# DLRM tower on one core: ScalarE's work ordered by piece, the third layer's result moved to the other bank, the last tile's first layer split in halves, and two groups to a PSUM copy in the first tile

**Profile.** The page is one execution under the profiler, slowest core; times in us unless marked ns, Lnnn a source line. Parts: engine busy times, 40 slices in busy tenths (PEclk is TensorE's granted clock), DMA queues, the critical chain, the costliest instruction groups (busy, mean ns, idle before and its releaser), DMA issues.

```text
span 120.3 us, 3890 instructions
## 1 busy us (share of the span) xinstructions
PE 104.9 (87%) x1616; PEld 91.7 (76%) x1616; DVE 72.2 (60%) x208; ACT 66.1 (55%) x196; POOL 70.3 (58%) x77
## 2 busy tenths in 40 slices
PE   4949995905999999999998699989999899967992
PEld 4936783704788888899886699969998799847990
DVE  0099625989668998920198935784557935680111
ACT  7535214069429959395399744683727935572102
POOL 6777777778787777777677776777775000000000
PEclk9996899995599999999999999999999999999999
DMA  2999999999983219957121221212212000000000
GB/s 55 213 280 246 233 234 230 215 254 220 247 202 89 64 45 297 312 100 290 46 71 52 50 64 48 65 50 55 60 44 68 11 0 8 5 0 0 5 0 1
DMA packets 5264, 13.62 MB, mean 113 GB/s; under 512 B 1855, under 2 KB 2495, under 8 KB 4618
## 3 DMA queue, kind: packets, MB, share of 16 engines
q1 hardware_dynamic: 3070, 8.90, 29.6%
q0 software_dynamic: 2176, 4.46, 15.5%
HBM read 13.36 MB, written 0.00 MB: 111 GB/s over the span
## 4 chain that ended last, share of the span: by engine, by line
PE 64%; DMA 16%; ACT 9%; SPq 4%; issue 3%; DVE 3%; ACTq 0%
PE dots_ps L495 20%; PE acc_ps L466 19%; DMA dots<-in_pick_tables 16%; PE dots_ps L579 7%; ACT dots L185 5%; PE turn_ps L560 5%; PE acc_ps L495 3%; PE acc_ps L472 3%; DVE dots L185 3%; SPq L208 3%; PE turn_ps L466 3%; PE dots_ps L472 1%; ACT y_sb L369 1%; PE acc_ps L477 1%; SPq L213 1%
## 5 line engine op out<-in xcount | busy, mean ns | idle before, releaser
L290 POOL DMA_INDIRECT raw<-in_table,rows_sb x64 | 64.5, 1008 | 19.5 <-issue 19.5
L185 DVE COPY dots<-dots_ps 32x48 f32<-32x48 f32 (+1 forms) x128 | 27.1, 212 | 14.0 <-PE dots_ps L579 11.9
L495 PE MATMUL dots_ps<-onehot,tab_hi 125*128 125x512 f32 (+1 forms) x80 | 30.1, 419 | 3.3 <-ACT tab_hi L377 1.9
L322 DVE TENSOR_SCALAR onehot<-pick_ids_sb,pick_rows_sb 125x1024 fp32r<-125x1024 int16 x36 | 26.0, 761 | 7.4 <-PE dots_ps L495 4.3
L185 ACT COPY dots<-dots_ps 32x48 f32<-32x48 f32 (+1 forms) x128 | 24.6, 192 | 6.7 <-PE dots_ps L579 5.1
L495 PE MATMUL dots_ps<-onehot,tab_lo 125*128 125x512 f32 (+1 forms) x80 | 27.6, 384 | 0.0
L466 PE MATMUL acc_ps<-dots,tab 128*128 128x128 f32 x196 | 23.6, 278 | 2.7 <-ACT y_sb L369 1.5
L466 PEld LDWEIGHTS acc_ps<-dots,tab 128*128 128x128 f32 x196 | 22.4, 192 | 3.3 <-issue 2.0
L495 PEld LDWEIGHTS dots_ps<-onehot,tab_hi 125*128 125x128 f32 x80 | 16.8, 212 | 7.2 <-ACT tab_hi L377 3.7
L495 PEld LDWEIGHTS dots_ps<-onehot,tab_lo 125*128 125x128 f32 x80 | 15.9, 198 | 2.6
L377 ACT CAST tab_hi<-tab 125x1024 fp32r<-125x1024 f32 x8 | 8.1, 1047 | 14.5 <-DMA tab<-in_pick_tables 9.1
(11 more groups left out here) (40 smaller groups left out, 73.7 us busy)
## 6 DMA issues: line engine op xcount, KB each, us to landing
tab<-in_pick_tables SPq DMA_DIRECT2D x3, 896.0 KB
pick_ids_sb<-in_pick_ids SPq DMA_DIRECT2D x5, 256.0 KB, 13.3
raw<-in_table,rows_sb POOLq DMA_INDIRECT x64, 3.1
tab<-in_w SPq DMA_DIRECT2D x1, 1024.0 KB, 5.4
tab<-in_pick_tables SPq DMA_DIRECT2D x2, 448.0 KB
dots<-in_pick_tables SPq DMA_DIRECT2D x1, 896.0 KB
tab<-in_w SPq DMA_DIRECT2D x1, 768.0 KB, 5.2
w_sb<-in_w SPq DMA_DIRECT2D x1, 512.0 KB, 6.1
```

The costliest lines, as they stand in the source:

```text
L185: last = engine_copy(dst, src)
L290: pool.indirect_dma_start(raw[:, g % RAW_RING, k, :], None, table, bass.IndirectOffsetOnAxis(rows_sb[:, at:at + 1], 0)).then_inc(last_raw_ ...
L322: nc.vector.tensor_scalar(onehot[0:PICK_K, at % ONEHOT_RING, :], pair_ids(n), pick_rows_sb[0:PICK_K, c:c + 1], None, ALU.is_equal).then_in ...
L495: return nc.tensor.matmul(pair_ps(p, s0)[:, i, s0:s1], part[0:PICK_K, p % TABLE_RING, i, EMBED * c:EMBED * (c + 1)], onehot[0:PICK_K, (p * ...
```

**Old kernel.**

- time, median of 3 runs: 121.81 us (120.93 to 121.91)
- profiled execution: 122.1 us, its span 120.3 us
- TensorE, VectorE, ScalarE, GpSimd busy: 104.9, 72.2, 66.1, 70.3 us
- mean granted TensorE clock: 0.957 of full speed
- warm-up products (line 491): 28 instructions, 1.69 to 7.29 us
- first pair's products: 9.15 to about 18.2 us
- tables of pairs 1 and 2 landed, first casts: 17.48 and 25.02 us
- products of the last pair, first half of the samples: 51.61 to 55.45 us
- pace of the gathers on GpSimd: one gather per 1.25 to 1.7 us from 3.28 us on, never held by a semaphore
- last group turned by TensorE (t15): 102.85 us
- TensorE waits for y_sb (line 369) before line 466: 1.5 us in 3 waits, longest 0.7 us

**Reference program.**

```python
e = jnp.stack([tbl_0[ids[:, 0]], ..., tbl_26[ids[:, 26]]], axis=1)      # 512 x 27 x 128
dot = jnp.einsum('bnd,bmd->bnm', e, e)
z = dot.reshape(512, 27 * 27)[:, idx]                                  # the 351 pairs i < j
h = jnp.concatenate([z, dense_ctx], axis=1)
h = jnp.maximum(h @ W_top1 + b_top1, 0.0)
h = jnp.maximum(h @ W_top2 + b_top2, 0.0)
y = h @ W_top3
```

**Patch.** OUT_ORDER names ScalarE's pieces one by one: a (cast the two tables of a pair), q (the distance), p (the last one-hot), o (the pair's result out of PSUM), so that the cast of pair 2 stands behind the last one-hot of pair 1 and the copies of t0 and t1. TensorE's warm-up has 22 products instead of 14. The third layer writes bank 1 of acc_ps instead of bank 0, and the wait for its copy moves from the next tile's first product to its third chunk. For the last tile, chunks 2 and 3 of layer 1 come ahead of the third layer of tile 2, chunks 0 and 1 behind it, and layer 2 adds in the order 2, 3, 0, 1. In the first tile one copy takes the same columns of two groups (two banks), so that a pair of groups leaves in 8 copies on each engine instead of 16, after the second group's products.

```diff
@@ -43,9 +43,9 @@
 
 
 PE_ORDER = """p0 t0 p1 t1 h1 t2 p2 t3 h2 p3 t4 h3 t5 p4 t6 r4 t7 d0 d1 s4 d2 d3 t8 d4 u0 d5 v0 t9 d6 x0 d7 y0
-             t10 d8 u1 t11 d9 v1 t12 d10 x1 d11 y1 t13 d12 u2 t14 d13 v2 t15 d14 d15 x2 y2 z3""".split()
-OUT_ORDER = """p0 p1 t0 h1 t1 p2 t2 h2 t3 p3 h3 t4 p4 h4 t5 r4 t6 t7 d0 d1 s4 d2 d3 t8 d4 u0 d5 v0 t9 d6 x0 d7 y0
-             t10 d8 u1 t11 d9 v1 t12 d10 x1 d11 y1 t13 d12 u2 t14 d13 v2 t15 d14 d15 x2 y2 z3""".split()
+             t10 d8 u1 t11 d9 v1 t12 d10 x1 d11 y1 t13 d12 u2 t14 d13 v2 t15 d14 d15 x2 z3 y2 w3""".split()
+OUT_ORDER = """p0 a1 p1 t0 t1 a2 o0 q2 t2 o1 p2 a3 q3 t3 o2 p3 a4 q4 t4 t5 o3 p4 r4 t6 t7 d0 d1 s4 d2 d3 t8 d4 u0 d5 v0 t9 d6 x0 d7 y0
+             t10 d8 u1 t11 d9 v1 t12 d10 x1 d11 y1 t13 d12 u2 t14 d13 v2 t15 d14 d15 x2 z3 y2 w3""".split()
 
 TURNS_AMONG_PICKS = 8
 PAIRS = PICKS // 2
@@ -156,13 +156,13 @@
         FIRST_FETCHES = 2
         WIDE_AT = 128 * (FETCHES - FIRST_FETCHES)
         DOTS_OUTS = SET // 2
-        kinds = {"p": "pick", "h": "pick_second", "r": "last_pick_near", "s": "last_pick_far", "t": "turn", "d": "dots", "u": "layer1_first", "v": "layer1_second",
-                 "x": "layer2", "y": "layer3", "z": "last_tile"}
+        kinds = {"a": "tables_ahead", "o": "pick_out", "q": "distance", "p": "pick", "h": "pick_second", "r": "last_pick_near", "s": "last_pick_far", "t": "turn", "d": "dots", "u": "layer1_first", "v": "layer1_second",
+                 "x": "layer2", "y": "layer3", "z": "last_tile_first", "w": "last_tile_rest"}
         pe_order, out_order = ([(kinds[x[0]], int(x[1:])) for x in order] for order in (PE_ORDER, OUT_ORDER))
 
         def last_h1_ps(m):
 
-            return (acc_ps, turn_ps)[m // 2][:, m % 2, 0:TILE]
+            return dots_ps[:, 2 + m, 0:TILE] if m < 2 else turn_ps[:, m - 2, 0:TILE]
 
         def turn_out(engine_copy, g, bank):
 
@@ -178,6 +178,14 @@
         def dots_out(engine_copy, g, samples, out):
 
             tile, at = g // GROUPS_PER_TILE, SETS * (g % GROUPS_PER_TILE)
+            if tile == 0:
+                for s in samples if g % 2 == 1 else ():
+                    for c, (j0, j1) in enumerate(QUAD_COLS):
+                        src = dots_ps[QUAD * s:QUAD * (s + 1), g - 1:g + 1, 0:SETS * FEATURES].rearrange("p b (q j) -> p j b q", j=FEATURES)[:, j0:j1]
+                        dst = dots[QUAD * c:QUAD * (c + 1), 0:j1 - j0, 0, s, at - SETS:at + SETS].rearrange("p t (b q) -> p t b q", b=2)
+                        last = engine_copy(dst, src)
+                    last.then_inc(out, 2)
+                return
             for s in samples:
                 for c, (j0, j1) in enumerate(QUAD_COLS):
                     src = dots_ps[QUAD * s:QUAD * (s + 1), g % 4, 0:SETS * FEATURES].rearrange("p (q j) -> p j q", j=FEATURES)[:, j0:j1, :]
@@ -350,11 +358,13 @@
                         dve.wait_ge(layer3_done, n)
                     dve.wait_ge(layer2_b, n + 1)
                     dve_relu(h2[:, 1, :], acc_ps[:, 1, 0:TILE], b2_sb[:, 1:2]).then_inc(h2_b, 1)
-                elif kind == "last_tile":
+                elif kind == "last_tile_first":
                     dve.wait_ge(layer2_b, n)
-                    for i, m in enumerate((1, 3)):
-                        dve.wait_ge(layer1_b, n + 1 + i)
-                        dve_relu(h1[:, m, :], last_h1_ps(m), b1_sb[:, m:m + 1]).then_inc(h1_b, 1)
+                    dve.wait_ge(layer1_b, n + 1)
+                    dve_relu(h1[:, 3, :], last_h1_ps(3), b1_sb[:, 3:4]).then_inc(h1_b, 1)
+                elif kind == "last_tile_rest":
+                    dve.wait_ge(layer1_b, n + 2)
+                    dve_relu(h1[:, 1, :], last_h1_ps(1), b1_sb[:, 1:2]).then_inc(h1_b, 1)
                     dve.wait_ge(layer3_done, n)
                     dve.wait_ge(layer2_b, n + 1)
                     dve_relu(h2[:, 1, :], dots_ps[:, 1, 0:TILE], b2_sb[:, 1:2]).then_inc(h2_b, 1)
@@ -367,7 +377,7 @@
             def y_out_of_psum(n):
                 act.wait_ge(layer3_done, n + 1)
                 nc.scalar.copy(y_sb[:, n * TILE:(n + 1) * TILE].rearrange("p (q s) -> p s q", s=SET),
-                               acc_ps[0:1, 0, 0:TILE].rearrange("p (s q) -> p s q", s=SET)).then_inc(y_ready, 1)
+                               acc_ps[0:1, 1, 0:TILE].rearrange("p (s q) -> p s q", s=SET)).then_inc(y_ready, 1)
 
             def high_half(n):
                 p = n // 2
@@ -404,15 +414,15 @@
                         high_half(0)
                         high_half(1)
                         id_distance(1)
-                    if n + 1 < PAIRS:
-                        high_half(2 * n + 2)
-                        high_half(2 * n + 3)
-                    if n >= 1:
+                    else:
                         last_onehot(n)
-                elif kind == "pick_second":
-                    pick_out_of_psum(n - 1)
-                    if n + 1 < PAIRS:
-                        id_distance(n + 1)
+                elif kind == "tables_ahead":
+                    high_half(2 * n)
+                    high_half(2 * n + 1)
+                elif kind == "pick_out":
+                    pick_out_of_psum(n)
+                elif kind == "distance":
+                    id_distance(n)
                 elif kind == "last_pick_near":
                     act.wait_ge(near_picked, 1)
                     pair_out(nc.scalar.copy, n, 0, BATCH // 2).then_inc(pick_out, 1)
@@ -448,11 +458,13 @@
                     act_relu(h2[:, 0, :], acc_ps[:, 0, 0:TILE], b2_sb[:, 0:1]).then_inc(h2_a, 1)
                 elif kind == "layer3":
                     y_out_of_psum(n)
-                elif kind == "last_tile":
+                elif kind == "last_tile_first":
                     act.wait_ge(layer2_b, n)
-                    for i, m in enumerate((0, 2)):
-                        act.wait_ge(layer1_a, n + 1 + i)
-                        act_relu(h1[:, m, :], last_h1_ps(m), b1_sb[:, m:m + 1]).then_inc(h1_a, 1)
+                    act.wait_ge(layer1_a, n + 1)
+                    act_relu(h1[:, 2, :], last_h1_ps(2), b1_sb[:, 2:3]).then_inc(h1_a, 1)
+                elif kind == "last_tile_rest":
+                    act.wait_ge(layer1_a, n + 2)
+                    act_relu(h1[:, 0, :], last_h1_ps(0), b1_sb[:, 0:1]).then_inc(h1_a, 1)
                     act.wait_ge(layer3_done, n)
                     act.wait_ge(layer2_a, n + 1)
                     act_relu(h2[:, 0, :], dots_ps[:, 0, 0:TILE], b2_sb[:, 0:1]).then_inc(h2_a, 1)
@@ -467,23 +479,24 @@
                                             start=t == 0, stop=t == STEPS - 1)
                 return last
 
-            def layer2(k, m, out):
-
-                return nc.tensor.matmul(out, w2_sb[:, k, 128 * m:128 * (m + 1)], h1[:, k, :], start=k == 0, stop=k == CHUNKS1 - 1)
+            def layer2(i, k, m, out):
+
+                return nc.tensor.matmul(out, w2_sb[:, k, 128 * m:128 * (m + 1)], h1[:, k, :], start=i == 0, stop=i == CHUNKS1 - 1)
 
             def layer3(n):
+                if n >= 1:
+                    pe.wait_ge(y_ready, n)
+                if n < TILES - 1:
+                    pe.wait_ge(h2_b, n + 1)
                 for k in range(CHUNKS2):
                     pe.wait_ge((h2_a, h2_b)[k], n + 1)
-                    last = nc.tensor.matmul(acc_ps[0:1, 0, 0:TILE], w3_sb[:, k:k + 1], h2[:, k, :], start=k == 0, stop=k == CHUNKS2 - 1)
+                    last = nc.tensor.matmul(acc_ps[0:1, 1, 0:TILE], w3_sb[:, k:k + 1], h2[:, k, :], start=k == 0, stop=k == CHUNKS2 - 1)
                 last.then_inc(layer3_done, 1)
 
             def tile_dots_out(n):
 
                 pe.wait_ge(dots_out_act, DOTS_OUTS * GROUPS_PER_TILE * (n + 1))
                 pe.wait_ge(dots_out_dve, DOTS_OUTS * GROUPS_PER_TILE * (n + 1))
-                if n >= 1:
-                    pe.wait_ge(y_ready, n)
-                    pe.wait_ge(h2_b, n)
 
             def keep_warm(products):
 
@@ -529,7 +542,7 @@
                 return last
 
             pe.wait_ge(ident_ready, 2)
-            keep_warm(14)
+            keep_warm(22)
             for kind, n in pe_order:
                 if kind == "pick":
                     if n >= 2:
@@ -571,8 +584,9 @@
                     pe.wait_ge(turn_out_a, n + 1)
                     pe.wait_ge(turn_out_b, n + 1)
                     if n >= 4:
-                        pe.wait_ge(dots_out_act, DOTS_OUTS * (n - 3))
-                        pe.wait_ge(dots_out_dve, DOTS_OUTS * (n - 3))
+                        done = n - 3 if n >= 2 * GROUPS_PER_TILE else (n - 2) // 2 * 2
+                        pe.wait_ge(dots_out_act, DOTS_OUTS * done)
+                        pe.wait_ge(dots_out_dve, DOTS_OUTS * done)
                     for q in range(SETS):
                         for s in range(SET):
                             sample = emb[:, n * GROUP + SET * q + s, :]
@@ -600,19 +616,22 @@
                         for k in range(CHUNKS1):
                             if m == 0 and k == 2:
```

(17 more changed lines are left out.)

**Outcome.** The edit saved 4.3% of the run time.

| | before | after |
|---|---|---|
| median of 10 runs, us | 122.06 (120.21 to 124.91) | 118.61 (115.44 to 119.4) |
| profiled execution, span, us | 122.1, 120.3 | 117.43, 115.6 |
| mean granted clock of the profiled execution | 0.957 | 0.998 |
| mean of that clock over more runs | 0.971 (28 runs) | 0.987 (12 runs) |
| TensorE, VectorE, ScalarE, GpSimd busy, us | 104.9, 72.2, 66.1, 70.3 | 102.9, 69.4, 64.3, 69.6 |

The ratio is 0.957, with a 95% interval of 0.945 to 0.969: 4.3% faster. It leaves out runs more than 1.5% above their kernel's fastest, and of the twelve executions after the change only three (115.44, 116.2 and 116.59 us) are within that. Taken on the 121.81 us of the prediction it is 116.5 us; the ratio of the two medians, which leaves nothing out, is 0.972.

The account below looks back on a forecast made before the run. TensorE was taken to bound the kernel nearly throughout, with VectorE becoming the limit in the reordered pairs. Gains of 5.1, 0.6, 0.7 and 0.9 us sum to 7.3, giving 114.5 us; predicted 114.6, range 112.9 to 117.3.

Parts of the forecast that it names:

- the main one: Pairs stage: with ScalarE's new order the last pair's first half ends at 50.3 us instead of 55.45, 5.1 us gained.
- The danger that the forecast named: ScalarE's new order delays casts and VectorE in each pair, half clock returns, all gain is lost: 123 us; slower given 0.02.
- the 2 us reckoned with: TensorE's 5.1 us at half clock after its 4.02 us wait for the copy of t0 costs about 2 us more.
- two groups to a copy, 0.6 us: Last copies of tile 0: 8 larger ones take some 2.3 us instead of 3.65; 0.8 us at most, 0.6 taken.
- the longer warm-up ... lies ahead of slack: Kernel start: the longer warm-up ends before or near the first cast, ahead of slack; no term in the sum.
- the waits for y_sb, 0.7 us: Ahead of tiles 1 and 2: the waits for y_sb go, 0.7 us gained.
- the last tile, 0.9 us: Last tile starts at 107.7 instead of 109.14 us, with 0.45 us of third layer now inside: 0.9 us gained.

**Why the prediction was right in the main and too large in the sum.**

The forecast was 114.6 us (its sum gives 114.5), 5.9% under the 121.81 us measured before, with a range of 112.9 to 117.3. By the measured ratio, 0.957 (0.945 to 0.969), the kernel after takes 116.5 us on that scale, inside the range; the median of all ten runs, 118.61 us, lies above it. Direction and main mechanism were right, the sum of 7.3 us was too large: 5.3 us by the ratio, 4.7 us between the two profiled executions, 3.4 us by the medians. Of the four terms, the main one (5.1 us for the last pair's first half) was met within 0.3 us in the profiled execution, and the three small ones (0.6, 0.7 and 0.9 us) came to -0.5, -0.1 and 0.45 us.

**The main cause of the gain is ScalarE's order.** Before, ScalarE stood in its order at a cast (the high half of a table) whose tables landed at 25.02 us, and the one-hot that TensorE needed and the copy of turned rows that held TensorE up stood behind that cast: TensorE idled for 4.02 us and then ran for 5.1 us at a granted clock of 0.50. With the order alone changed in the old kernel, the stretch from the first product of pair 1 (of pairs 0 to 4) to the end of the last pair's first half fell from 34.95 to 30.30 us, and the kernel became 2.2% faster (ratio 0.978, 0.971 to 0.986). With the order alone put back in the new kernel, that stretch was 33.93 us against 29.27, and the kernel was only 1.2% faster than before (ratio 0.988, 0.981 to 0.996). Both differ by 4.7 us in that stage, but each execution had half clock in other places, so the match is chance. At full clock throughout, in the old kernel with its hole filled by 17 idle products, the stretch was 32.61 us: of the 5.7 us between old and new, 3.3 us are the order by itself and 2.3 us the half clock, each from one execution.

**The forecast for that stage held.** It said that TensorE would get 6 us ahead and then meet VectorE, whose seven one-hots and four low parts take about 7.7 us a pair; that VectorE's last low part would end at 49.2 us and the half pair at 50.3. They ended at 49.31 and about 50.6. Some luck is in this: VectorE began pair 2 at 28.03 us and not 27.5, and then took 7.5 and 7.2 us a pair. The two engines now run nearly level. TensorE had no wait from 21.21 us on until this one, for the last low part:

```profile
49.46 0.36 PE L508 MATMUL dots_ps<-onehot,tab_hi 125*128 125x256 f32 x1 [0.61 <-DVE tab_lo L315]
```

The danger that the forecast named, that the new order would delay the casts and with them VectorE, cost little: VectorE waited 0.39 and 0.32 us for the casts of pairs 2 and 3, and the granted clock was 1.00.

What the forecast did not say is that one move is not enough. With only the cast of pair 2 moved, ScalarE stood 3.18 us at the cast of pair 3 and TensorE lost 2.19 us ahead of the turn of the fourth group, and the gain was 1.0% (ratio 0.990, 0.979 to 1.001). The pieces of the later pairs have to be reordered too.

**In part mis-sized, perhaps: the profile it was reckoned from.** The savings were read from an execution with a mean granted clock of 0.957 and taken off a median of other runs. In 28 further runs the old kernel's mean clock was 0.971: those near 0.957 took 122.9 us on average, those near 0.971 122.0 and those at 0.986 121.2. Time at half clock is dear where TensorE sets the pace: in the old kernel with the new order alone 28 products of the last tile took 4.99 us instead of 3.36. So what the half clock after the hole cost in a typical run may be less than the 2 us reckoned with; no run shows where the half clock stood in it. Filling the 4.0 us hole with 17 idle products, and changing nothing else, made no difference in time that shows (ratio 0.998, 0.992 to 1.005), though in the one execution of ten at full clock the stage was 2.3 us shorter. Which run meets which stretch stays open.

**Failed step: two groups to a copy, 0.6 us.** The forecast was that one copy for two groups of dot products, instead of one for each, would let the first layer of the first tile start 0.6 us sooner. The copies themselves were as forecast (2.24 us on VectorE for the last two groups, against 3.65). But copies of two groups start only after the second group. Counted from the turn of the seventh group (t6), the last of them ended after 11.97 us, where single ones had ended after 11.76 in the old kernel and ended after 11.51 when they were put back in the new one. And TensorE stood still inside the products, for 0.41, 0.77 and 1.19 us. So the first layer started 12.35 us after t6, where it was 11.86 us before; with one group to a copy in the new kernel it started after 11.61 us, and with the larger copies but the old warm-up of 14 products after 11.94. In this stage the larger copies brought nothing; what they do to the whole kernel's time is not shown.

**Failed step: "the longer warm-up ... lies ahead of slack".** It does so at its own place, but it is 16 more pairs of instructions in TensorE's stream, and TensorE halts at fixed places of that stream. In the dot products of the first five groups (d0 to d4) it halted behind product 81 of d0 and d1, behind the last of d2 and behind product 57 of d4: 127 and 126 pairs apart, 252 to 254 instructions. With 14 products the holes moved by 16 and 15 pairs, the one of 1.19 us left d4, the first layer started after 11.94 us and not 12.35, and the kernel ran at 0.961 of the old one (0.953 to 0.968; median 116.33 us). So the term put at nothing was a loss of about 0.4 us in this stage, by one execution of each; a gain in the whole kernel's time from the shorter warm-up is not shown. With 17 idle products (34 pairs) added to the old kernel in another place a hole of 1.39 us stood behind d4's product 39; by the spacing of 126 pairs, from product 79 of d2 and d3 in the old kernel, it should be behind 38. The place is fixed, the size is not: behind the same product 57 of d4 three executions had 0.97, 1.19 and 1.68 us. The profile's DMA queue of kind "instruction" moved 13 packets of together 0.21 MB, 16 KB each. The Trainium skill, Runtime: NRT & Kernel Launch, section "Instruction fetch mechanics", says that an engine's instructions come in blocks of 16 KiB, 256 of them, and that crossing a block is mostly hidden; the spacing and the packets agree, the last point does not hold in the dot products, where 64 pairs run in 0.75 us. That loading is the reason is inferred from spacing and shift; it was not taken away by itself.

**Failed step: the waits for y_sb, 0.7 us.** TensorE's waits for the copy of the third layer's result ahead of tiles 1 and 2 are gone, but right behind them stood VectorE's copies of the dots. In the old kernel these ended at 80.39 us and the copy of y at 80.60, so only 0.2 us could be won ahead of tile 1, and TensorE now waits 0.79 us for VectorE there. From the first layer of tile 0 to that of tile 2 the old kernel takes 27.89 us and the new one 27.99. This was a wait of two releasers, of which only the later one was named. The old execution was a quick one, though: three others with the old third layer took 28.45 to 28.60 us, three others with the new one 27.72 to 28.01. On average the new ones are 0.5 us shorter; why is not shown.

**Half of it: the last tile, 0.9 us.** Its first layer starts 12.84 us after that of tile 2 instead of 14.10, 1.26 us sooner (1.4 was forecast). From there to the last copy of y it takes 10.02 us instead of 9.21: the third layer of tile 2, now inside, costs 0.53 us, and the rest lies in the seams between the pieces. 0.45 us is left. Beyond that, in two of the four executions with the old last tile the two waits ahead of it (1.0 and 0.7 us) were followed by half clock, 24.93 us for the stretch instead of 23.3; none of the four with the new last tile has it (22.78 to 22.86). On average over these executions the stretch is 1.3 us shorter. With the 0.5 us of the stage before, and 0.4 us lost ahead of the first layer of tile 0, the smaller parts come to about 1.4 us, which is what they were worth with ScalarE's old order (1.2%). Four single executions on each side carry this sum; that the half clock comes in half of the runs is not shown.

**What to carry to other kernels.**

Where an engine that works in order waits for a transfer, look at what stands behind it in its order that another engine already needs, and move it ahead; then do the same for every later round, or the hole comes back one round on. Before adding up small waits, look for the second releaser behind each, and take the granted clock of several runs, not of one profile, as the base. An instruction added where there is slack shifts everything behind it in the engine's stream, and can move one of TensorE's halts to where it costs time.

**What the runs showed of the hardware that was not expected.**

- TensorE's granted clock differs from run to run of the same kernel: 0.957, 0.971 or 0.986 for the old kernel, 0.971, 0.985 or 1.00 for most runs of the new one. After an idle of 2.78 us (18.4 to 21.2 us in the profile after) it stayed at 2.4 GHz; after 2.40 us in the old kernel with the new order alone it was at 1.2 GHz from 21 to 24 us, and after 1.95 us in the new kernel with one group to a copy from 22 to 25 us. The idle time alone does not tell.
- TensorE halts of up to 1.7 us (the new kernel with the old order, inside d4) come every 126 or 127 pairs of short matmul and weight load, and move with the number of instructions ahead of them.
- A copy of 32 x 112 elements out of PSUM takes 242 ns on ScalarE and 273 ns on VectorE, against 196 and 214 ns for 32 x 56: twice the elements for about a quarter more time. The Trainium skill, VectorE: DVE Perf Modes, section on the TRN2 errata, gives ScalarE's copies out of PSUM 172 cycles and one more for each element of a row, at 1.2 GHz, which with 112 elements makes an estimate of 237 ns, near the 242 ns here.
